# Recommender tower on one core: swapped halves of 32 fields copied by ScalarE instead of by DMAs of the sync engine

## The chip, the cores and the metric

One Trainium2 chip, one of its cores, one launch. The metric is the device time in microseconds (us) of that core. Three runs of the kernel before gave 430.05, 430.13 and 431.86 us, a median of 430.13.

## The reference, cut to what matters

```python
e = jnp.stack([tbl_f[ids[:, f]] for f in range(32)], axis=1)      # (1024, 32, 64), float32
p, q = e[:, ids_x, :], e[:, ids_y, :]                              # all 496 pairs x < y
z = einsum('bpj,bpj->bp', einsum('bpi,pij->bpj', p, w), q)         # w: (496, 64, 64)
h = concatenate([z, dense_ctx], axis=1)                            # 496 + 16 features
h = maximum(h @ W_top1 + b_top1, 0)                                # 512
h = maximum(h @ W_top2 + b_top2, 0)                                # 256
y = h @ W_top3                                                     # (1024, 1)
```

For every example of the batch, 32 embedding rows are looked up; each pair of fields (x, y) gives one number, the row of x times a 64 x 64 matrix of the pair, times the row of y. The 496 numbers and 16 dense values go through a small network.

## The kernel before

**Layout.** Everything is float32 with the batch in the free dimension. `xs` holds the looked-up rows transposed: one slot is a couple of fields, the first field in partitions 0 to 63 and the second in 64 to 127. The batch is cut into five stages of 128, 128, 256, 256 and 256 columns (`STAGES`, L31); call the first two narrow and the others wide. Each stage runs 31 steps, numbered k = 0 to 30 (`all_steps`, L73). A step multiplies four duos of weight tiles with `xs` (L520) into `pbuf`, a ring of three buffers of PSUM, in two units in a wide stage and one in a narrow one.

**Groups and steps.** Four fields are a group g = 0 to 7, two couples 2g and 2g+1. Group g has g "fold" steps, so they stand at k = 0 (g = 1), 1 and 2 (g = 2), 3 to 5, 7 to 10, 11 to 15, 16 to 21 and 23 to 29. VectorE multiplies their products with `quarters` (L443): the group's rows cut in quarters of 32 partitions and each spread to its place. The pairs inside groups stand in three "plain" steps, k = 6, 22 and 30. VectorE multiplies these by L458, with two slots of `xs` or with a copy of them whose halves are put in other places, `special`. Step 6 needs specials of groups 0, 1 and 2, step 22 of 3, 4 and 5, step 30 of 6 and 7.

**Where the pieces come from.** GpSimd issues 256 indirect DMAs that gather rows of the tables into `rows` (L350), a ring of 32 chunks; a gather waits on `transposed` until its chunk is free. At a step named in `BUNDLES` (L34: step, first couple, number of couples; a negative step lies in the stage before) TensorE transposes a bundle into `tps`, the one PSUM bank for that (L502). ScalarE then copies it to `xs` (L370) and copies its quarters, eight small ACTIVATEs a group (L384). TensorE may use `tps` again once `x_ready` and `quarters_copied` of all earlier bundles are there (`bank_is_free`, L488). During stage 3 the network of the first 512 columns runs in `tps` too (L554 to L566, `MLP_AT`), with ScalarE's relus (L398 to L402).

**Specials.** The sync engine (SP) issues them: `load_specials` (L289) waits for `x_ready` of the last couple it needs and for `drained` of the plain step that used the tile last, then issues four DMAs a group from `xs` to `special` (L307), 12, 12 and 8 of them at SP's steps 3, 14 and 27 (`SWAPPED_AT`, L66). The same queue carries the weights, 256 KB a step, eight steps ahead (`load_weights`, L283); a load waits until TensorE has finished the step that used its slot.

**Sums.** `sum_step` (L524) adds the products of a step over partitions by matmuls into `zacc` (L547), 8 matmuls for a folded step and 16 for another. `SUMS_AT` (L42) says after which step of the main loop which sums run: `(25, 18)` is, after step 25, the sums up to and without step 18. After every eighth step ScalarE copies `zacc` to `zs` (`keep_block`, L388), and the first sum of the next eight waits for it. `FOLDS_AT` (L52) says where VectorE adds halves of products (L467); in the last stage GpSimd does that for 25 of the steps (L357), after its last gather.

**Order.** Each engine runs its own program in order. In ScalarE's loop a step first handles the bundles of that step, then relus, then `keep_block`:

```python
for k in range(STEPS):
    for b in bundles_at(s, k):
        copy_bundle(b)
    ...
    for t, n in sums_after(s, k):
        if n % BLOCK == BLOCK - 1:
            keep_block(t, n // BLOCK)
```

Of the kernel before, what the change touches and what calls it, by code (L numbers as in the profile page):

```python
# [5 lines left out]
FIELDS, EMBED, BATCH, DENSE = 32, 64, 1024, 16  # L6
PAIRS = FIELDS * (FIELDS - 1) // 2
P = 128
# [13 lines left out]
RING = 36 * COLS  # L22
W_RING = 8
W_FIRST = 3
ROWS_RING = 32
XS_RING = 32
Q_RING = 8
SPECIALS = 3
MLP_GROUPS = 7

STAGES = ((0, 128), (128, 128), (256, 256), (512, 256), (768, 256))  # L31
# [1 line left out]

BUNDLES = (  # L34
# [5 lines left out]
)  # L40

SUMS_AT = (  # L42
# [16 lines left out]
)  # L59
FOLDED = [[k for of in plan.values() for k in of] for plan in FOLDS_AT]  # L60
# [1 line left out]
POOL_FOLDED = (  # L62
    0, 1, 2, 3, 4, 7, 8, 10, 11, 12, 13, 14, 15, 16, 17, 18, 20, 21, 23, 24, 25, 26, 27, 28, 29
)

SWAPPED_AT = {6: 3, 22: 14, 30: 27}  # L66

MLP_STAGE, MLP_AT = 3, (4, 6, 12, 19, 20, 22, 29)
LAST = len(STAGES) - 1
# [45 lines left out]

def specials_of(k):
    return [duo[2][1] for duo in STEPS_OF[k] if duo[2][0] == "special"]


def parts(s):  # L120
# [73 lines left out]
def x_slot(s, j):  # L194
    return (COUPLES * s + j) % XS_RING
# [6 lines left out]
def build(nc, out, ids, tables, wtiles, wtop1, btop1, wtop2, btop2, wtop3, dense_rows, eye, ones, ones4):  # L202
# [4 lines left out]
    with ctx:  # L207
        def sb(name, shape, dt=f32):
            return ctx.enter_context(nc.sbuf_tensor(name, shape, dt))
# [4 lines left out]
        def sem(name):  # L214
            return ctx.enter_context(nc.semaphore(name))
# [3 lines left out]
        xs = sb("xs", [P, XS_RING, WIDE])  # L219

        quarters = sb("quarters", [P, Q_RING, 2, WIDE])
        special = sb("special", [P, SPECIALS, 2, WIDE])
        weights = sb("weights", [P, W_RING, STEP * P])
        prod = sb("prod", [P, RING])
        zs = sb("zs", [P, BLOCKS, BATCH])
# [25 lines left out]
        transposed = sem("transposed")  # L251
        x_ready = sem("x_ready")
        quarters_copied = sem("quarters_copied")
        special_loaded = sem("special_loaded")
        products = sem("products")
        drained = sem("drained")
        folded = sem("folded")
# [23 lines left out]
        @block.sync  # L281
        def _(sp):
            def load_weights(b):  # L283
                if b >= W_RING:

                    sp.wait_ge(products, units_before(*divmod(b - W_RING + 1, STEPS)))
                sp.dma_start(weights[:, b % W_RING, :], wtiles[b % STEPS]).then_inc(weights_loaded[b % W_RING], 16)

            def load_specials(s, k):  # L289
                cols = STAGES[s][1]  # L290
                sp.wait_ge(x_ready, bundles_with(s, 2 * max(specials_of(k)) + 1))

                before = [n for n in SWAPPED_AT if n < k]
                if before:
                    sp.wait_ge(drained, units_before(s, max(before) + 1))
                elif s:
                    sp.wait_ge(drained, units_before(s - 1, max(SWAPPED_AT) + 1))
                lower, upper = slice(0, EMBED), slice(EMBED, P)
                for n, g in enumerate(specials_of(k)):
                    first, second = xs[:, x_slot(s, 2 * g), 0:cols], xs[:, x_slot(s, 2 * g + 1), 0:cols]  # L300
                    if g % 2 == 0:
                        pieces = ((first, upper), (second, upper)), ((first, lower), (second, upper))
                    else:
                        pieces = ((second, lower), (first, upper)), ((first, lower), (second, lower))
                    for f in range(2):
                        for to, (of, half) in zip((lower, upper), pieces[f]):
                            sp.dma_start(special[to, n, f, 0:cols], of[half, :]).then_inc(special_loaded, 16)  # L307

            sp.dma_start(idx[:, 0:2 * COUPLES], ids[:, 0:2 * COUPLES]).then_inc(first_ids_loaded, 16)
            load_weights(0)  # L310
            sp.dma_start(ident[:], eye).then_inc(consts_loaded, 16)
            sp.dma_start(window[:], ones).then_inc(consts_loaded, 16)
            sp.dma_start(window4[:], ones4).then_inc(consts_loaded, 16)
            sp.dma_start(idx[:, 2 * COUPLES:], ids[:, 2 * COUPLES:]).then_inc(ids_loaded, 16)
            for b in range(1, W_FIRST):
                load_weights(b)
            for s in range(len(STAGES)):
                for k in range(STEPS):
                    for plain, at in SWAPPED_AT.items():
                        if at == k:  # L320
                            load_specials(s, plain)
                    now = STEPS * s + k
                    for b in range(W_FIRST if now == 0 else now + W_RING - 1, now + W_RING):
                        if b < STEPS * len(STAGES):
                            load_weights(b)
                    if now == DENSE_LOADED_AT:
                        sp.dma_start(dense[:], dense_rows).then_inc(dense_loaded, 16)
                    if now == MLP_LOADED_AT:
                        for to, of in ((wt1, wtop1), (wt2, wtop2), (wt3, wtop3), (b1, btop1), (b2, btop2)):
                            sp.dma_start(to[:], of).then_inc(mlp_loaded, 16)  # L330
            for h in range(HALVES):
                sp.wait_ge(relu_done, MLP_GROUPS * (h + 1))
                sp.dma_start(out[:, h * COLS:(h + 1) * COLS], ys(h)).then_inc(y_stored, 16)
            sp.wait_ge(y_stored, 16 * HALVES)
# [26 lines left out]
        def _(act):  # L361
            def copy_bundle(b):
                _, s, first, couples = ALL_BUNDLES[b]
                cols, slot = STAGES[s][1], x_slot(s, first)
                act.wait_ge(transposed, b + 1)
                if COUPLES * s + first >= XS_RING:

                    act.wait_ge(drained, units_before((COUPLES * s + first - XS_RING) // COUPLES + 1))
                of = tps[:, 0:couples * cols].rearrange("p (n c) -> p n c", c=cols)
                nc.scalar.activation(xs[:, slot:slot + couples, 0:cols], of, ACT.Copy).then_inc(x_ready, 1)  # L370
                for j in range(first, first + couples, 2):
                    if j:
                        copy_quarters(s, j // 2, tps[:, (j - first) * cols:(j - first + 2) * cols])

            def copy_quarters(s, g, of):
                number, cols = (GROUPS - 1) * s + g - 1, STAGES[s][1]
# [45 lines left out]
        def _(dve):  # L422
            def multiply_unit(s, k, u):
# [6 lines left out]
                if kind == "fold":  # L430

                    number_of = (GROUPS - 1) * s + g - 1
                    at = number_of % Q_RING
                    dve.wait_ge(quarters_copied, number_of + 1)
                    if n == 1:
                        to, of = to.rearrange("p (t c) -> p t c", c=cols), buffer(number)[:, :, 0:cols]
                        q = quarters[:, at, part:part + 1, 0:cols].to_broadcast([P, 2, cols])
                    else:

                        to = to.rearrange("p (t h c) -> p t h c", h=2, c=cols)  # L440
                        of = buffer(number).rearrange("p b c -> p (b c)").rearrange("p (t h c) -> p t h c", h=2, c=cols)
                        q = quarters[:, at:at + 1, :, 0:cols].to_broadcast([P, n, 2, cols])
                    done = nc.vector.tensor_tensor(to, of, q, ALU.mult)  # L443
                else:
                    to = to.rearrange("p (t h c) -> p t h c", h=n, c=cols)
                    for h in range(n):
                        duo = n * u + h
                        kind, g, other = STEPS_OF[k][duo][2]
                        if kind == "special":
                            dve.wait_ge(special_loaded, 16 * 4 * (GROUPS * s + sum(  # L450
                                len(specials_of(of)) for of in SWAPPED_AT if of <= k)))
                            q = special[:, specials_of(k).index(g), :, 0:cols]
                        else:
                            dve.wait_ge(x_ready, bundles_with(s, other))
                            one, two = x_slot(s, g), x_slot(s, other)
                            q = xs[:, one:two + 1:two - one, 0:cols]
                        of = buffer(number)[:, :, h * cols:(h + 1) * cols]
                        done = nc.vector.tensor_tensor(to[:, :, h, :], of, q, ALU.mult)  # L458
# [243 lines left out]
```

## Time and profile before

| what | value |
|---|---|
| median of three runs | 430.13 us |
| time of the profiled execution | 432.47 us |
| span of that execution in the trace | 430.7 us |
| granted clock of TensorE, mean, 1.0 is full | 0.996 |
| TensorE (PE) busy | 399.8 us, 93% |
| VectorE (DVE) busy | 332.1 us, 77% |
| GpSimd (POOL) busy | 306.8 us, 71% |
| ScalarE (ACT) busy | 125.0 us, 29% |
| DMA traffic | 60.52 MB, mean 141 GB/s |

The span is what the trace covers; the time of the execution has 1.8 us more around it. The profiled execution took 2.3 us more than the median. Busy shares are averages over five stages; which engine sets the pace has to be read stage by stage, from the idle time of the engine that is nearly full and from what ended each idle stretch.

### The profile page before, as it was taken

The page shows a single profiled execution, that of the slowest core. Times are in us where ns is not written, and L with a number is a line of the kernel's source. Part 1 is how long each engine was busy: PE and PEld are TensorE (multiplying, and loading weights), DVE is VectorE, ACT ScalarE, POOL GpSimd, SP SyncE. Part 2 cuts the span into 40 slices and gives each one's busy share as a digit, 9 for nine tenths or more (in the row PEclk, how much of TensorE's full clock was granted, in tenths as well). Part 3 has the DMA queues.
Part 4 walks back from the last instruction along what each step waited for, and adds up shares of the span by engine and source line. Part 5 has one row for each costly group of instructions (what it writes and reads, how often), then busy time and mean ns, then how long its engine had stood idle before and what let it go on. Part 6 is the DMA issues. An engine that isn't in the chain of part 4 may idle for free.

```text
span 430.7 us, 11302 instructions
## 1 busy us (share of the span) xinstructions
PE 399.8 (93%) x4672; PEld 288.3 (67%) x4672; DVE 332.1 (77%) x369; ACT 125.0 (29%) x346; POOL 306.8 (71%) x285
## 2 busy tenths in 40 slices
PE   0777979979999999999999999999999999999997
PEld 0576868978977776766766666655667767767542
DVE  0168664886988789999988989997989988999400
ACT  1344330624063314210642303311336333000021
POOL 5777777777777777777777777777778658959400
PEclk9999999989999999999999999999999999999999
DMA  7349575585865854545646434623544534531000
GB/s 224 86 130 286 136 253 168 131 271 135 266 204 137 288 156 117 183 123 145 154 127 151 118 103 103 188 62 93 142 126 128 166 99 111 168 113 29 2 0 0
DMA packets 44951, 60.52 MB, mean 141 GB/s; under 512 B 10083, under 2 KB 20579, under 8 KB 44773
## 3 DMA queue, kind: packets, MB, share of 16 engines
q1 hardware_dynamic: 36708, 51.41, 39.1%
q0 software_dynamic: 8192, 8.40, 10.2%
q8 instruction: 37, 0.61, 0.6%
q14 instruction: 14, 0.11, 0.1%
HBM read 51.38 MB, written 0.00 MB: 119 GB/s over the span
## 4 chain that ended last, share of the span: by engine, by line
PE 80%; issue 4%; DVE 4%; POOL 3%; DMA 3%; ACT 3%; SPq 2%; DVEq 0%
PE pbuf L520 47%; PE zacc L547 19%; PE tps L502 4%; POOL rows L350 3%; PE pbuf L554 3%; DVE prod L443 3%; PE tps L554 3%; PE tps L560 2%; SPq L307 2%; PE pbuf L560 2%; ACT quarters L384 2%; DMA weights<-wtiles_d 1%; DVE prod L467 1%; PE tps L566 1%; DMA special<-xs 1%
## 5 line engine op out<-in xcount | busy, mean ns | idle before, releaser
L443 DVE TENSOR_TENSOR prod<-pbuf,quarters 128x1024 f32<-128x1024 f32 x224 | 259.4, 1216 | 63.0 <-PE pbuf L520 34.7
L350 POOL DMA_INDIRECT rows<-tbl_d,idx x256 | 248.1, 969 | 80.2 <-issue 77.2
L520 PE MATMUL pbuf<-xs,weights 64*128 64x256 f32 (+1 forms) x2480 | 247.5, 350 | 5.5 <-DVE prod L458 3.0
L520 PEld LDWEIGHTS pbuf<-xs,weights 64*128 64x128 f32 x2480 | 201.3, 193 | 49.1 <-issue 29.6
L547 PE MATMUL zacc<-prod,window 128*32 128x256 f32 (+1 forms) x1960 | 93.4, 332 | 3.8 <-ACT zs L390 2.8
L384 ACT ACTIVATE quarters<-tps 32x256 f32<-32x256 f32 (+1 forms) x280 | 92.6, 331 | 2.9
L547 PEld LDWEIGHTS zacc<-prod,window 128*32 128x32 f32 x1960 | 55.3, 109 | 35.9 <-issue 11.9
L357 POOL TENSOR_TENSOR prod<-prod 128x1024 f32<-128x1024 f32 x25 | 58.5, 2368 | 16.1 <-DVE prod L443 16.0
L370 ACT ACTIVATE xs<-tps 128x512 f32<-128x512 f32 (+1 forms) x36 | 19.8, 551 | 131.8 <-PE tps L502 125.3
L467 DVE TENSOR_TENSOR prod<-prod 128x512 f32<-128x512 f32 (+1 forms) x80 | 45.7, 621 | 0.2
L502 PE MATMUL tps<-ident,rows 128*128 128x128 f32 x128 | 22.7, 296 | 18.5 <-DMA rows<-tbl_d,idx 15.7
L390 ACT ACTIVATE zs<-zacc 128x256 f32<-128x256 f32 (+1 forms) x15 | 5.1, 341 | 101.4 <-PE zacc L547 101.4
L502 PEld LDWEIGHTS tps<-ident,rows 128*128 128x128 f32 x128 | 13.7, 145 | 28.6 <-issue 27.7
L458 DVE TENSOR_TENSOR prod<-pbuf,special 128x512 f32<-128x512 f32 (+1 forms) x40 | 21.8, 576 | 4.8 <-PE pbuf L520 2.5
L554 PE MATMUL tps<-zs,wt 128*128 128x512 f32 x32 | 14.8, 604 | 0.0
L554 PE MATMUL pbuf<-zs,wt 128*128 128x512 f32 x32 | 14.3, 599 | 0.0
L458 DVE TENSOR_TENSOR prod<-pbuf,xs 128x512 f32<-128x512 f32 (+1 forms) x20 | 11.5, 576 | 3.3 <-PE pbuf L520 3.3
L554 PEld LDWEIGHTS pbuf<-zs,wt 128*128 128x128 f32 x32 | 5.9, 190 | 7.5 <-issue 7.5
L398 ACT ACTIVATE h1s<-tps,b 128x512 f32<-128x512 f32 x4 | 2.8, 688 | 27.1 <-PE tps L554 27.1
L554 PEld LDWEIGHTS tps<-zs,wt 128*128 128x128 f32 x32 | 5.7, 189 | 7.2 <-issue 7.2
L398 ACT ACTIVATE h1s<-pbuf,b 128x512 f32<-128x512 f32 x4 | 2.7, 687 | 19.0 <-PE pbuf L554 19.0
L560 PE MATMUL tps<-h1s,wt 128*128 128x512 f32 x16 | 7.4, 605 | 0.0
(14 smaller groups left out, 24.7 us busy)
## 6 DMA issues: line engine op xcount, KB each, us to landing
weights<-wtiles_d SPq DMA_DIRECT2D x155, 256.0 KB
special<-xs SPq DMA_DIRECT2D x96, 64.0 KB
rows<-tbl_d,idx POOLq DMA_INDIRECT x256, 2.7
special<-xs SPq DMA_DIRECT2D x64, 32.0 KB
wt<-wtop_d SPq DMA_DIRECT2D x1, 1024.0 KB
dense<-dense_d SPq DMA_DIRECT2D x1, 512.0 KB
wt<-wtop_d SPq DMA_DIRECT2D x1, 512.0 KB
idx<-ids_d SPq DMA_DIRECT2D x1, 112.0 KB, 2.8
```

The source lines that it names most:

```text
L350: pool.indirect_dma_start(rows[:, c % ROWS_RING, f * EMBED:(f + 1) * EMBED], None, tables[2 * j + f], bass.IndirectOffsetOnAxis(ap=idx[:, ...
L357: nc.gpsimd.tensor_tensor(both[:, :, 0, :], both[:, :, 0, :], both[:, :, 1, :], ALU.add).then_inc(pool_folded, 1)
L370: nc.scalar.activation(xs[:, slot:slot + couples, 0:cols], of, ACT.Copy).then_inc(x_ready, 1)
L384: done = nc.scalar.activation(quarters[PART * n:PART * (n + 1), number % Q_RING, part, 0:cols], of[at:at + PART, n // 2 * cols:(n // 2 + 1 ...
L443: done = nc.vector.tensor_tensor(to, of, q, ALU.mult)
L458: done = nc.vector.tensor_tensor(to[:, :, h, :], of, q, ALU.mult)
L467: nc.vector.tensor_tensor(both[:, :, 0, :], both[:, :, 0, :], both[:, :, 1, :], ALU.add).then_inc(folded, 1)
L502: done = nc.tensor.transpose(tps[:, c * P:(c + 1) * P], rows[:, (start + c) % ROWS_RING, :], ident[:])
L520: done = nc.tensor.matmul(to[:, n, :], weights[a:a + EMBED, b % W_RING, duo * P:(duo + 1) * P], xs[a:a + EMBED, x_slot(s, i // 2), 0:cols] ...
L547: done = nc.tensor.matmul(zacc[32 * g:32 * (g + 1), 0:cols], ones_at, products_at(s, k, at, 1), start=(n == 0 and part == 0), stop=((n == ...
L554: done = nc.tensor.matmul(bank, wt1[:, kb, m * P:(m + 1) * P], zs[:, kb, h * COLS:(h + 1) * COLS], start=(kb == 0), stop=(kb == BLOCKS - 1))
L560: done = nc.tensor.matmul(bank, wt2[:, kb, m * P:(m + 1) * P], h1s[:, kb, :], start=(kb == 0), stop=(kb == H1 // P - 1))
```

## The change

ScalarE makes the copies in `special`. The tile gets room for all eight groups (from 3 to 8 slots of 2 KB a partition), `rows` goes from 32 to 27 chunks (16 to 13.5 KB a partition) and `quarters` from 8 to 6 slots (16 to 12 KB). `copy_special` runs for each group of a bundle after the bundle's quarters: four ACTIVATEs of 64 partitions by the stage's columns, from SBUF to SBUF, after two waits, on ScalarE's own `x_ready` and on `drained` of the step of the stage before that used the slot. VectorE waits for `special_copied` instead of `special_loaded`, and SP loses `load_specials` with its waits. The first bundle of stage 1 moves from step -6 to -5 (step 26 of stage 0), the sums of stage 0 after step 25 end at 16 instead of 18, and in stage 3 the folds of steps 15 to 21 come in the order of their numbers.

```diff
-ROWS_RING = 32
+ROWS_RING = 27
 XS_RING = 32
-Q_RING = 8
-SPECIALS = 3
+Q_RING = 6
...
-    ((-6, 0, 4), (1, 4, 4), (6, 8, 4), (14, 12, 4)),
+    ((-5, 0, 4), (1, 4, 4), (6, 8, 4), (14, 12, 4)),
...
-    ((16, 8), (23, 14), (25, 18), (29, 26), (33, 31)),
+    ((16, 8), (23, 14), (25, 16), (29, 26), (33, 31)),
...
-    {1: (0,), 2: (2,), 4: (3, 4), 8: (7, 8), 11: (9, 10, 11), 12: (12,), 17: (14, 16, 17), 18: (18,), 19: (15, 19),
-     21: (21,), 22: (20,), 25: (23, 25), 28: (27,), 30: (28,)},
+    {1: (0,), 2: (2,), 4: (3, 4), 8: (7, 8), 11: (9, 10, 11), 12: (12,), 17: (14, 15, 16), 18: (17,), 19: (18, 19),
+     21: (20,), 22: (21,), 25: (23, 25), 28: (27,), 30: (28,)},
...
-SWAPPED_AT = {6: 3, 22: 14, 30: 27}
...
+def plain_step(g):
+    return [k for k in range(STEPS) if g in specials_of(k)][0]
...
-        special = sb("special", [P, SPECIALS, 2, WIDE])
+        special = sb("special", [P, GROUPS, 2, WIDE])
...
-            def load_specials(s, k):
-                cols = STAGES[s][1]
-                sp.wait_ge(x_ready, bundles_with(s, 2 * max(specials_of(k)) + 1))
...
-                            sp.dma_start(special[to, n, f, 0:cols], of[half, :]).then_inc(special_loaded, 16)
...
-                    for plain, at in SWAPPED_AT.items():
-                        if at == k:
-                            load_specials(s, plain)
...
                         copy_quarters(s, j // 2, tps[:, (j - first) * cols:(j - first + 2) * cols])
+                for j in range(first, first + couples, 2):
+                    copy_special(s, j // 2)
+
+            def copy_special(s, g):
+
+                cols = STAGES[s][1]
+                act.wait_ge(x_ready, bundles_with(s, 2 * g))
+                if s:
+
+                    act.wait_ge(drained, units_before(s - 1, plain_step(g) + 1))
+                lower, upper = slice(0, EMBED), slice(EMBED, P)
+                first, second = xs[:, x_slot(s, 2 * g), 0:cols], xs[:, x_slot(s, 2 * g + 1), 0:cols]
+                to = special[:, g, :, 0:cols]
+                if g % 2 == 0:
+                    nc.scalar.activation(to[lower, 0, :], first[upper, :], ACT.Copy)
+                    nc.scalar.activation(to[upper, 0, :], second[upper, :], ACT.Copy)
+                    nc.scalar.activation(to[lower, 1, :], first[lower, :], ACT.Copy)
+                    done = nc.scalar.activation(to[upper, 1, :], second[upper, :], ACT.Copy)
+                else:
...
+                done.then_inc(special_copied, 1)
...
-                            dve.wait_ge(special_loaded, 16 * 4 * (GROUPS * s + sum(
-                                len(specials_of(of)) for of in SWAPPED_AT if of <= k)))
-                            q = special[:, specials_of(k).index(g), :, 0:cols]
+                            dve.wait_ge(special_copied, GROUPS * s + g + 1)
+                            q = special[:, g, :, 0:cols]
```

## Rows read from the trace of the kernel before

**Rows 1.** The stretches view: us, then each engine's busy time (instructions), clock, DMA.

```profile
75.00:100.00 25.00, 21.98 (x429) 20.48 (x426) 19.19 (x26) 9.56 (x34) 18.90 (x21) 0.93 0.66 195
150.00:200.00 50.00, 49.91 (x524) 35.07 (x522) 46.47 (x47) 11.81 (x30) 38.11 (x40) 1.00 0.55 149
```

**Rows 2.** Timeline of TensorE: start us, us, instructions, idle before and its releaser.

```profile
24.26 0.66 PE L502 MATMUL tps<-ident,rows 128*128 128x128 f32 x2 [2.30 <-DMA rows<-tbl_d,idx]
...
36.20 0.41 PE L502 MATMUL tps<-ident,rows 128*128 128x128 f32 x2 [1.73 <-issue]
...
55.96 1.16 PE L520 MATMUL pbuf<-xs,weights 64*128 64x128 f32 x16 [1.34 <-DMA weights<-wtiles_d]
...
64.75 1.08 PE L547 MATMUL zacc<-prod,window 128*32 128x128 f32 x32 [1.09 <-ACT zs L390]
...
89.67 6.36 PE L520 MATMUL pbuf<-xs,weights 64*128 64x128 f32 x80 [2.59 <-DVE prod L458]
...
111.77 5.07 PE L520 MATMUL pbuf<-xs,weights 64*128 64x128 f32 x80
```

**Rows 3.** The stretches view around 90 us, columns as in rows 1.

```profile
90.00:91.00 1.00, 1.00 (x16) 1.00 (x14) 1.00 (x2) 0.00 (x0) 0.69 (x2) 0.59 0.92 244
91.00:92.00 1.00, 1.00 (x14) 1.00 (x13) 1.00 (x2) 0.00 (x0) 0.76 (x1) 0.50 0.97 356
```

**Rows 4.** Timeline of SP, the queue that issues weights and specials.

```profile
27.99 6.84 SPq L287 DMA_DIRECT2D weights<-wtiles_d  x8
...
39.98 8.71 SPq L307 DMA_DIRECT2D special<-xs  x12
48.73 8.76 SPq L287 DMA_DIRECT2D weights<-wtiles_d  x11
...
77.84 8.36 SPq L307 DMA_DIRECT2D special<-xs  x12
```

**Rows 5.** Timeline of VectorE, the steps around two of those stalls.

```profile
37.76 1.23 DVE L443 TENSOR_TENSOR prod<-pbuf,quarters 128x1024 f32<-128x1024 f32 x1 [0.74 <-PE pbuf L520]
39.25 6.88 DVE L443 TENSOR_TENSOR prod<-pbuf,quarters 128x1024 f32<-128x1024 f32 x6 [0.27 <-ACT quarters L384]
...
88.11 0.76 DVE L458 TENSOR_TENSOR prod<-pbuf,special 128x256 f32<-128x256 f32 x2 [2.33 <-DMA special<-xs]
```

**Rows 6.** Timeline of GpSimd: the last gather of the bundle transposed at 36.20.

```profile
31.79 0.95 POOL L350 DMA_INDIRECT rows<-tbl_d,idx  x1 [0.31 <-issue]
```

**Rows 7.** Indirect DMAs of line 350: microseconds to landing.

```profile
DMA to landing us min/median/max: 2.4/2.7/5.3
```

**Rows 8.** Timeline of ScalarE: sixteen narrow and eight wide quarters, and gaps ahead.

```profile
84.09 0.60 ACT L370 ACTIVATE xs<-tps 128x512 f32<-128x512 f32 x1 [2.80 <-issue]
84.58 4.47 ACT L384 ACTIVATE quarters<-tps 32x128 f32<-32x128 f32 x16
...
224.49 0.60 ACT L370 ACTIVATE xs<-tps 128x512 f32<-128x512 f32 x1 [1.25 <-PE tps L502]
224.98 3.07 ACT L384 ACTIVATE quarters<-tps 32x256 f32<-32x256 f32 x8
```

**Rows 9.** TensorE in stage 3: the products, then the network's first group.

```profile
224.38 3.72 PE L520 MATMUL pbuf<-xs,weights 64*128 64x256 f32 x32
228.14 3.67 PE L554 MATMUL tps<-zs,wt 128*128 128x512 f32 x8
```

**Rows 10.** TensorE's transposes of two later bundles.

```profile
223.79 0.66 PE L502 MATMUL tps<-ident,rows 128*128 128x128 f32 x4
...
298.71 0.66 PE L502 MATMUL tps<-ident,rows 128*128 128x128 f32 x4
```

**Rows 11.** Timeline of GpSimd: two gathers, and two folds of stage 4.

```profile
214.06 0.95 POOL L350 DMA_INDIRECT rows<-tbl_d,idx  x1 [0.30 <-issue]
...
313.43 0.95 POOL L350 DMA_INDIRECT rows<-tbl_d,idx  x1 [0.30 <-PE tps L502]
...
345.77 4.69 POOL L357 TENSOR_TENSOR prod<-prod 128x1024 f32<-128x1024 f32 x2 [5.26 <-DVE prod L443]
```

More of the change, by code:

```diff
@@ L253, in build @@
         quarters_copied = sem("quarters_copied")
-        special_loaded = sem("special_loaded")
+        special_copied = sem("special_copied")
         products = sem("products")
@@ L287, in load_weights @@
                 sp.dma_start(weights[:, b % W_RING, :], wtiles[b % STEPS]).then_inc(weights_loaded[b % W_RING], 16)
-            def load_specials(s, k):
-                cols = STAGES[s][1]
-                sp.wait_ge(x_ready, bundles_with(s, 2 * max(specials_of(k)) + 1))
[L293 to L306, printed above, removed]
-                            sp.dma_start(special[to, n, f, 0:cols], of[half, :]).then_inc(special_loaded, 16)
             sp.dma_start(idx[:, 0:2 * COUPLES], ids[:, 0:2 * COUPLES]).then_inc(first_ids_loaded, 16)
@@ L373, in copy_bundle @@
                         copy_quarters(s, j // 2, tps[:, (j - first) * cols:(j - first + 2) * cols])
+                for j in range(first, first + couples, 2):
[14 more added lines that the diff above has]
+                else:
+                    nc.scalar.activation(to[lower, 0, :], second[lower, :], ACT.Copy)
+                    nc.scalar.activation(to[upper, 0, :], first[upper, :], ACT.Copy)
+                    nc.scalar.activation(to[lower, 1, :], first[lower, :], ACT.Copy)
+                    done = nc.scalar.activation(to[upper, 1, :], second[lower, :], ACT.Copy)
+                done.then_inc(special_copied, 1)
             def copy_quarters(s, g, of):
```

## The prediction, made before the changed kernel was built or run

> **What bounds the kernel now.** First the stretches. From 150 us on TensorE is busy 49.9 of 50 us while VectorE is at 46.5 and ScalarE at 11.8; the stretch from 75 to 100 us has only 22.0 of 25 and a granted clock of 0.93 [rows 1]. So TensorE sets the pace, and what can be won is its idle time. The span of 430.7 less its 399.8 busy leaves 30.9 us. In the timeline of TensorE, 16.2 of these lie before 24.26, where it waits for the first gathers, and 2.2 behind its last matmul. Some 12 are left, nearly all before 90 us. Four stalls make 6.75 of them [rows 2]: 1.73 at 36.20, 1.34 at 55.96, 1.09 at 64.75, 2.59 at 89.67. The other places are under 0.9 each. The reader should ask of each of the four what ended it, and then what would be late next.
>
> **Stall at 89.67, a special.** VectorE stood 2.33 us for the special of step 6 in stage 1 [rows 5], and TensorE ran out of free buffers behind it. SP issued these 12 DMAs from 77.84 in 8.36 us [rows 4]. With the change groups 0 and 1 are copied with the bundle of step -5, and group 2 right behind the quarters of its own bundle, which end 2.80 us before 84.09 [rows 8], at 81.3; four narrow copies later it is there, at about 82.4. VectorE wants it at 88.11 - 2.33 = 85.8. What is late next is the quarters of group 4 for step 7: the first eight of those that start at 84.58 end at 86.8 [rows 8], and VectorE, with the four products of step 6 done in 1.3 us, wants them at 87.1. The stall goes whole, with 0.3 us to spare: **-2.6**.
>
> **The clock behind it.** After that pause TensorE was granted 0.59 and then 0.50 of its clock, the lower of its levels, 1.2 GHz [rows 3]; 80 matmuls took 6.36 us where 80 of the same form took 5.07 at the full 2.4 GHz [rows 2]. Without the pause: **-1.3**.
>
> **Stall at 55.96, a weight.** SP issued specials from 39.98 to 48.7, and eleven loads of weights that had been due stood behind them and went out together [rows 4]; TensorE waited for one. Without specials in the queue each load goes out when its slot is free. 256 KB per step of 2 to 3 us is some 100 GB/s: **-1.3**.
>
> **Stall at 36.20, a gather.** The last gather of this bundle was issued at 31.79 [rows 6]; with the median landing of 2.7 us it would be there at 34.5, when TensorE stopped. It seems to have taken up to 4.4, within the greatest landing time of 5.3 [rows 7]; the row names no releaser, but the other things this transpose waits for were there. At that time eight loads of weights, held back while SP issued twelve specials, filled the DMA engines [rows 4]. Spread out they should not. VectorE is next: it has 0.74 + 0.27 = 1.0 us of slack ahead of 39.25 and then six steps without a gap [rows 5]. So not 1.7, but **-1.0**, with 0 as the other end, if weight loads in any order delay the gather.
>
> **Stall at 64.75, an order.** After step 25 TensorE sums up to step 17, and the sum of step 16 waits until ScalarE has copied `zacc`; ScalarE had the bundle of the same step ahead of it, a copy to `xs` and eight quarters of 2.21 us together. The change puts that bundle one step later and ends these sums at 16, so the copy of `zacc` goes first and nobody sums behind it: **-1.1**. Left at -6 with the specials of two groups behind the quarters it would have cost over 2 us more, so this part is also the remedy for the new work. The sums moved to step 29 are the same number; a ring of 18 narrow steps for products has room, as step 29 overwrites step 11.
>
> **The new work on ScalarE.** 5 stages x 8 groups x 4 = 160 copies. No ACTIVATE of the trace reads SBUF. The nearest rows are the quarters: sixteen narrow ones in 4.47 us, 0.28 each, and eight wide in 3.07, 0.384 each [rows 8]. Half as many partitions as here, but the copy of 128 partitions to `xs` shows that a row's length and not its height counts: 512 columns in 0.60 [rows 8]. So 64 x 0.28 + 96 x 0.384 = 54.8 us, which takes ScalarE from 125 to 180 of 430. The lower end is 0.2 a copy (the difference of 128 columns between the two forms is 0.11, the rest a fixed part that might be smaller), the upper is that 0.60; I take the quarters, the same operation and length. The Trainium skill (ScalarE: Activation LUTs, section What ACT_TABLE_LOAD costs) gives an ACTIVATE with immediate scale and bias 186 ns plus 0.833 ns a column, less about 93 ns of overlap back to back; by that a wide copy starts every 306 ns and a narrow one every 200, an estimate of 42 us in all. The quarters of this trace don't agree, they stand at 384 and 280.
>
> What counts is where the 1.1 us (narrow) or 1.5 us (wide) of a group, and 0.1 or so for its waits, don't fit into the gap behind the quarters. Most gaps in ScalarE's timeline are 2.5 to 12 us. The one ahead of 224.49 is 1.25 [rows 8], and eight more are from 0.8 to 2. There the next bundle's copy to `xs` is 0.3 to 0.9 late, but its products are a step or more away. Only behind 224.49 is someone close: the quarters end at 228.05 and the network's first group starts at 228.14, 0.04 after TensorE's products [rows 9]. **+0.5** for this and its like. Cover gone, the nine would cost up to 5. The waits of `copy_special` cost nothing: `x_ready` is long there behind eight quarters, and `drained` asks for a step of the stage before; for groups 0 to 2 that is step 6, when the earliest bundle is at step 21.
>
> **Smaller rings.** Slot for slot: a gather would have to wait for a bundle 27 chunks back. The tightest case in the whole trace is the gather at 313.43 [rows 11], which would need the transposes at 298.71 [rows 10]: 14 us too early to bind. Quarters wait for the group six back, at the latest one whose last step is a good 10 steps past. The SP loses 160 issues, the folds of stage 3 keep their number per step, 8.2 MB of traffic go. All zero.
>
> **What caps the gain.** Gathers run at GpSimd's own pace and don't get faster. The smallest distance later on is at 223.79 [rows 10]: the last gather for it was issued at 214.06 [rows 11] and would land 2.7 us later, at 216.8, so 7.0 us before it is used. GpSimd's folds of stage 4 start behind the last gather, but it stood 5.26 us before its sixth [rows 11], so they have time.
>
> **Sum.** 2.6 + 1.3 + 1.3 + 1.0 + 1.1 = 7.3, just over that cap, less 0.5: 6.8 us. On the profiled execution's 432.47 that is 425.7; on the median, 430.13, it is 423.3. The profiled one was 2.3 longer than the median, and if that lay in these stalls (two of them hang on DMAs), the median has less to win. I take the middle: **424.5**.
>
> **Rivals.**
> A, forecast: 422 to 428. Chance 0.72.
> B, the stalls only change their names: the gather at 36.20 stays, the special is replaced by the wait for group 4's quarters (1 us late instead of 0.3 early, if a narrow copy takes 0.45), the clock still drops, and the copies cost 2 instead of 0.5. Left are 1.1 + 1.3 + 1.5 of gain less 2 or so: 428 to 430. For it: ScalarE had only 2.8 us between its bundles at 81 us, where two groups of copies need 2.2. Against it: by the nearest rows they do fit. Chance 0.17.
> C, slower: ScalarE is in order, and the copies stand ahead of the next bundle, on which `tps`, and with it TensorE, waits. The point is a copy's price: at 0.75 wide and 0.55 narrow, twice the quarters' rate, a group takes 3.0 or 2.2 us, and the nine short gaps are overrun by 15 us in sum. If all reached TensorE the time would be 430.1 - 6.8 + 15 = 438; it decides against the change from about 9 us of new stalls, a wide copy of some 0.65. For it speaks that an SBUF operand is not in the trace; against it that the 512 columns take only 0.60. Chance 0.08. The Trainium skill (Perfetto Trace Analysis, section Tensor Engine Instruction) says ScalarE is a strict FIFO, so nothing passes a copy that waits; the 1.09 us at 64.75, where a copy of `zacc` stood behind quarters, agrees.
> D, much better than the cap, below 422: the many small waits of stages 0 and 1 go too, as the queue of weights is smooth. Chance 0.03.
>
> **Range and chances.** 0.5%, 2.15 us, is about what a measurement can tell from no change: the borders are 427.98 and 432.28. A is faster; B is the same; C is slower for most of its part. With D: faster 0.75, same 0.17, slower 0.08. The range reaches from the cap with a little of D, 421.8, to the middle of B, 429.0.
>
> **What would show it.** Right: no wait of VectorE for a special in stage 1, no dip of the clock near 90 us, no wait of TensorE for weights, none for the copy of `zacc` before the sum of step 16; a landing near 2.7 us for the gathers around 32 us; ScalarE at about 180 us with copies of 0.28 and 0.38; TensorE's busy time lower by about 1.3, all else idle time. Wrong: copies over 0.5 us; a wait of GpSimd for `transposed` of more than the few tenths of now; TensorE waiting at its transposes of stage 2 or 3 for gathers (the cap reached early); a dip of the clock elsewhere.

## The result, and the profile after

Twenty runs of each gave 431.94 us before and 429.27 after, a ratio of 0.9943 with a 95% interval from 0.9925 to 0.9962: 2.7 us or 0.6% faster, where 5.6 were forecast, and 0.3 above the forecast range. The three runs known at the forecast, 430.13, were a low draw of the kernel before, whose twenty reach from 429.7 to 434.1. The span of the profiled execution went from 430.7 to 427.3.

First the page of the changed kernel (busy us, share, instructions; then the granted clock in 40 slices):

```profile
PE 400.5 (94%) x4672; PEld 288.7 (68%) x4672; DVE 331.5 (78%) x369; ACT 184.5 (43%) x506; POOL 306.1 (72%) x285
...
PEclk9959999999999899999999999999999999999999
```

TensorE's busy time is 0.7 us more than before; its idle time fell by 4.1 us, from 30.9 to 26.8. ScalarE has 59.5 us more. Where the idle time went is seen in the timeline of TensorE, which answers to [rows 2]:

```profile
34.92 0.41 PE L503 MATMUL tps<-ident,rows 128*128 128x128 f32 x2
...
50.00 3.89 PE L521 MATMUL pbuf<-xs,weights 64*128 64x128 f32 x64
...
82.83 5.69 PE L521 MATMUL pbuf<-xs,weights 64*128 64x128 f32 x80 [0.16 <-DVE prod L459]
...
132.25 2.80 PE L548 MATMUL zacc<-prod,window 128*32 128x256 f32 x48 [0.27 <-DVE zs L474]
137.65 0.63 PE L503 MATMUL tps<-ident,rows 128*128 128x128 f32 x4 [2.61 <-issue]
138.21 5.41 PE L521 MATMUL pbuf<-xs,weights 64*128 64x256 f32 x32
143.55 1.93 PE L548 MATMUL zacc<-prod,window 128*32 128x256 f32 x32
...
224.88 3.67 PE L555 MATMUL tps<-zs,wt 128*128 128x512 f32 x8 [0.54 <-issue]
```

The four stalls of before are gone: nothing ahead of 34.92 and 50.00, nothing for the sum of step 16, 0.16 where 2.59 stood. Against the same transposes of before TensorE gets ahead, and then loses half of it at one place:

| transposes of stage, couples | before, us | after, us | ahead by |
|---|---|---|---|
| 1, 4 to 7 | 75.62 | 71.21 | 4.4 |
| 1, 12 to 15 | 100.24 | 92.19 | 8.1 |
| 2, 6 and 7 | 133.21 | 125.16 | 8.1 |
| 2, 8 and 9 | 143.02 | 137.65 | 5.4 |
| 2, 10 and 11 | 159.16 | 155.45 | 3.7 |

The new stall is 2.61 us at 137.65. The products behind it took 5.41 us for 32 matmuls where the same form takes 3.7 otherwise. The stretches view shows why, with the granted clock third from the end:

```profile
132.00:134.00 2.00, 1.75 (x33) 1.31 (x37) 2.00 (x3) 0.00 (x0) 1.68 (x2) 1.00 1.01 401
134.00:136.00 2.00, 1.04 (x20) 0.44 (x12) 0.36 (x1) 0.00 (x0) 1.39 (x3) 1.00 0.97 355
136.00:138.00 2.00, 0.35 (x3) 0.38 (x4) 0.00 (x0) 0.00 (x0) 1.54 (x2) 1.00 0.61 180
138.00:140.00 2.00, 2.00 (x16) 1.59 (x16) 0.61 (x1) 1.65 (x5) 1.54 (x2) 0.80 0.19 38
140.00:142.00 2.00, 2.00 (x12) 1.68 (x10) 1.52 (x2) 1.93 (x6) 1.39 (x3) 0.50 0.10 24
```

The DMA engines are full from 132 to 136 us, and behind the pause the clock falls to 0.50, the level of 1.2 GHz. What filled them stands in the timeline of SP, and what it did to the gathers in the landing times of line 328 from 130 to 136 us:

```profile
129.88 1.38 SPq L308 DMA_DIRECT2D wt<-wtop_d  x3
131.31 1.03 SPq L308 DMA_DIRECT2D b<-btop_d  x2
```

```profile
DMA to landing us min/median/max: 4.8/5.7/5.9
```

These are the loads of the network's weights, 1.5 MB, which SP issues at step 66 (`MLP_LOADED_AT`). The last gather for the bundle was issued at 131.88, and 5.7 us later is 137.6, when TensorE could go on. Before the change SP issued them at 142.49, seven us after the gather of that bundle should have landed, and right behind twelve specials:

```profile
133.75 7.57 SPq L307 DMA_DIRECT2D special<-xs  x12
141.37 1.08 SPq L287 DMA_DIRECT2D weights<-wtiles_d  x2
142.49 1.39 SPq L330 DMA_DIRECT2D wt<-wtop_d  x3
```

They are now 12.6 us earlier. SP's place in its program follows TensorE, as its loads of weights wait for TensorE's steps, while the gathers follow GpSimd's own pace; so 8.1 us of it are TensorE's lead. The other 4.5 are the specials that had stood ahead of the loads in the same queue. The run e3_after_old_order below shows that part: TensorE is there only 1.4 us ahead of the kernel before (131.83 against 133.21), and SP issues the loads at 136.55, 5.9 us earlier. With the lead alone they would have gone out at about 134.4 (142.49 - 8.1, an estimate), when the gather issued at 131.88 would have been landing at its usual 2.4 us. Both parts of the change together moved the loads in front of the gather; no run separates them at this place.

The new work of ScalarE by form (mean ns of one), one line of `copy_special`, and its timeline in stages 0 and 2:

```profile
L371 ACT ACTIVATE special<-xs 64x256 f32<-64x256 f32 x12 | 5.0, 417 | 0.3
```

```profile
12.85 0.31 ACT L366 ACTIVATE special<-xs 64x128 f32<-64x128 f32 x1
13.17 0.31 ACT L367 ACTIVATE special<-xs 64x128 f32<-64x128 f32 x1
...
118.70 0.41 ACT L374 ACTIVATE special<-xs 64x256 f32<-64x256 f32 x1
119.13 0.60 ACT L348 ACTIVATE xs<-tps 128x512 f32<-128x512 f32 x1
```

A copy starts every 0.32 us (narrow) or 0.43 (wide), and at 119.13 the copy to `xs` follows without a gap, where 0.81 us of idle time had been.

### The profile page after: what moved, and what is told of

Same layout as the page of the kernel before. It is cut to its first block, busy times and chain, and to the rows that moved or that the text cites. A ratio compares the mean times of both kernels' runs of the same rounds, so it can differ in the third digit from the quotient of the medians.

```text
span 427.3 us, 11320 instructions
## 1 busy us (share of the span) xinstructions
PE 400.5 (94%) x4672; PEld 288.7 (68%) x4672; DVE 331.5 (78%) x369; ACT 184.5 (43%) x506; POOL 306.1 (72%) x285
## 4 chain that ended last, share of the span: by engine, by line
PE 84%; DVE 5%; issue 5%; POOL 3%; ACT 2%; DMA 1%; DVEq 0%
PE pbuf L521 50%; PE zacc L548 20%; PE tps L503 4%; POOL rows L328 3%; PE pbuf L555 3%; DVE prod L445 3%; PE tps L555 3%; PE tps L561 2%; PE pbuf L561 2%; ACT quarters L386 2%; DVE prod L468 1%; PE tps L567 1%; DVE prod L459 1%; DMA rows<-tbl_d,idx 1%; DMA idx<-ids_d 0%
## 5 line engine op out<-in xcount | busy, mean ns | idle before, releaser
L335 POOL TENSOR_TENSOR prod<-prod 128x1024 f32<-128x1024 f32 x25 | 58.4, 2369 | 13.6 <-DVE prod L445 13.5
L371 ACT ACTIVATE special<-xs 64x256 f32<-64x256 f32 (+1 forms) x20 | 7.5, 374 | 0.5
```

The costliest lines, as they stand in the source:

```text
L335: nc.gpsimd.tensor_tensor(both[:, :, 0, :], both[:, :, 0, :], both[:, :, 1, :], ALU.add).then_inc(pool_folded, 1)
```

## The experiments

Theory **T1**: the moves of the prediction are worth what it said, and the loads of the network meet a gather that has nothing to spare. **T2**: GpSimd's own pace caps the gain, whatever the traffic. In all runs below "before" is the kernel before on the same chip.

### The loads of the network nine steps later

```diff
-DENSE_LOADED_AT, MLP_LOADED_AT = 10, 66
+DENSE_LOADED_AT, MLP_LOADED_AT = 10, 75
```

> The changed kernel with the five loads of the network's weights (1.5 MB) issued 9 steps later, at step 75 instead of 66. Theory T1: TensorE was 8 us ahead at 125 us, and these loads, now issued at 129.9 us, held up the gathers (5.7 us to landing), which cost 2.6 us of waiting at 137.65 and 1.7 us of half clock behind it. Then both go; the next gather that is short is the one transposed at 220, which has 3.3 us to spare, so the time falls by 3 to 4 us, to 425.5 to 426.5. Theory T2, the wait is GpSimd's own pace of gathers and no traffic: nothing changes, 429.3.

Measured: 425.71 us (425.20 to 426.12), ratio to before 0.9844 (0.9797 to 0.9892), 3.6 us under the changed kernel as T1 said. A repeat of the same kernel:

> The kernel of e1_after_mlp75 once more, on the chip of the run beside it: 425.7 within 0.7 us, with no execution above 427, since no pause of TensorE over 1 us is left behind 35 us after which its clock could fall.

It gave 425.90 (425.86 to 426.27), ratio 0.9877 (0.9861 to 0.9894). Landing times from 130 to 136 us, and the transposes of couples 8 and 9 in stages 2 and 3 in its timeline:

```profile
DMA to landing us min/median/max: 2.4/2.4/3.3
```

```profile
134.71 0.66 PE L503 MATMUL tps<-ident,rows 128*128 128x128 f32 x4
...
216.53 0.63 PE L503 MATMUL tps<-ident,rows 128*128 128x128 f32 x4 [1.03 <-issue]
```

The gathers land in 2.4 us again, the wait and the dip of the clock are gone, and TensorE is 8.3 us ahead at that bundle. At 216.53 comes the cap that the prediction named for 223.79, one us of it. In the trace of the repeat these two places have waits of 0.31 us (at 135.03) and 1.39 us (at 217.18): the gathers have next to nothing to spare even without the loads. T2 falls as the cause at 137 us; the wait at 216 us is of its kind.

The same edit on the kernel before:

> The kernel before with the same later loads of the network's weights. T1: before the change these loads were issued at 142.5 us, when the gather of that stretch had long landed, so moving them brings nothing: within 0.5 us of before. If these loads cost time in any kernel, it gains as the changed one does.

431.51 us, ratio 0.9987 (0.9955 to 1.0018): nothing, as T1 said.

### The loads earlier: steps 52 and 62

```diff
-DENSE_LOADED_AT, MLP_LOADED_AT = 10, 66
+DENSE_LOADED_AT, MLP_LOADED_AT = 10, 52
```

> The changed kernel with the network's loads at step 52, about 101 us, 14 steps earlier than its 66. The gathers of that stretch have over 8 us to spare. T1, these loads cost time only where they meet a gather that is short: as fast as at step 75, 425.7 within 0.7. If only later is better, because the loads compete with the weights of the narrow stages, 428 or more.

> The changed kernel with the network's loads at step 62, about 120 us, just ahead of the gather issued at 121.9 whose chunks are transposed at 125.2, with 0.6 us to spare. T1: that gather lands up to 3 us late, TensorE waits 2 to 3 us near 125 us, and sometimes loses some of its clock behind it: 427.5 to 430. If the collision at step 66 was one of its own, 425.7.

At step 52: 426.08 us (425.26 to 426.40), ratio 0.9855 (0.9799 to 0.9911). At step 62: 429.33 us (427.33 to 430.88), ratio 0.9939 (0.9910 to 0.9968). So it is no matter of later or earlier. The loads are free 14 steps ahead and 9 behind, and cost 3.6 us at 62 and at 66. The timeline of TensorE with the loads at step 62:

```profile
117.22 0.63 PE L503 MATMUL tps<-ident,rows 128*128 128x128 f32 x4 [0.87 <-ACT quarters L386]
...
129.16 1.08 PE L503 MATMUL tps<-ident,rows 128*128 128x128 f32 x4 [4.24 <-issue]
130.17 5.61 PE L521 MATMUL pbuf<-xs,weights 64*128 64x256 f32 x32
```

The wait has moved one bundle ahead, 4.24 us of it and again 5.6 instead of 3.7 us behind it. The last gather of this bundle was issued at 122.43. The gathers of a bundle count up one semaphore as their parts land, and the trace has its last record at 129.07, 6.6 us later and just before the transposes at 129.16: the whole wait is that gather. The trace is that of the slowest of ten executions, 430.88 us.

### The parts of the change

The order of stage 0, taken out of the changed kernel and put alone into the one before:

```diff
-    ((-5, 0, 4), (1, 4, 4), (6, 8, 4), (14, 12, 4)),
+    ((-6, 0, 4), (1, 4, 4), (6, 8, 4), (14, 12, 4)),
...
-    ((16, 8), (23, 14), (25, 16), (29, 26), (33, 31)),
+    ((16, 8), (23, 14), (25, 18), (29, 26), (33, 31)),
```

> The changed kernel with the old places of the first bundle of stage 1 (step -6) and of the sums of stage 0 (to 18 after step 25). By the prediction the copy of zacc then stands behind quarters and the copies of two groups: about 1.1 + 2.6 = 3.7 us of waiting near 64 us. T1: the later wait for a gather at 137.65 takes most of that in, as TensorE comes there later and the gather does not: the total is within 1 us of the changed kernel. T2': what is lost early stays lost, total 3.5 us over the changed kernel.

> The kernel before with only the new places of that bundle and of those sums. Expected: the wait of 1.09 us before the sum of step 16 goes and nothing else, 1.0 to 1.2 us under before. If stage 0 is limited by something else there, no change.

Out of the changed kernel: 431.53 us, 2.3 over it and no faster than before (0.9977, 0.9945 to 1.0009). Alone in the one before: 429.61, ratio 0.9954 (0.9919 to 0.9990), 1.8 us where 1.1 were expected. The row for the first:

```profile
64.52 1.93 PE L548 MATMUL zacc<-prod,window 128*32 128x128 f32 x32 [3.67 <-ACT zs L392]
```

3.67 us of waiting for the copy of `zacc`, just the 3.7 expected, and behind it half clock: 32 sums in 1.93 us instead of 1.08, 64 products in 5.49 instead of 3.84. At the transposes of couples 6 and 7 of stage 2 (131.83) this kernel is 6.7 us behind the changed one. At the next bundle (141.64) it is 4.0 behind, since it has no wait there, and 2.3 when the changed kernel has its clock back; 2.3 is also the difference of the medians. Both theories' numbers missed, 1 us and 3.5. Neither had counted the 2.5 us of clock near 64 us; that the later collision takes in a lead is T1's mechanism, and these traces show it.

The rings and the order of folds alone:

```diff
-ROWS_RING = 32
+ROWS_RING = 27
...
-Q_RING = 8
+Q_RING = 6
```

> The kernel before with the rings of the changed one (27 chunks of rows, 6 slots of quarters) and its order of folds in stage 3. Forecast: no change, within 0.5 us of before, and GpSimd waits for transposes no more than the 0.6 us of before. If the rings bind, GpSimd waits microseconds and the time is over before.

431.08 us, ratio 0.9983 (0.9949 to 1.0016); GpSimd waited 0.9 us for transposes in 3 places. Nothing, as forecast.

The kernel before with the new order and the later loads, so that only the place of the special copies (and the rings) is left between it and e1_after_mlp75:

> The kernel before, specials by DMAs of SP, with the new order in stage 0 and the network's loads at step 75. Against e1_after_mlp75 it differs by where the specials are copied, and by the rings. T1: without the collision the move of the specials to ScalarE is worth what the stalls at 36, 56 and 90 us held, 4 us, so this one stands at 429.5 to 430.5. If e1 gained from the later loads for a reason that has nothing to do with the gathers, this one gains too and stands near 427.

430.67 us, ratio 0.9977 (0.9944 to 1.0010). The move of the copies is worth 430.67 - 425.71 = 5.0 us where nothing collides. The twelve executions of the slower one reach from 428.2 to 433.0, so this is known to about a microsecond.

Both at once: the changed kernel with the loads at step 75, and with the old DMAs issued too in the narrow stages, into space nobody reads. ScalarE and SP wait for these DMAs too, but only a stage later or more.

```diff
+                        if at == k and s < 2:
+                            load_specials(s, plain)
...
+                            sp.dma_start(wt1[to, n, f * WIDE:f * WIDE + cols], of[half, :]).then_inc(spare_loaded, 16)
```

> The changed kernel with the network's loads at step 75, and in stages 0 and 1 SP issues the old DMAs as well, with their waits, into space that nobody reads (the copies of ScalarE stay those that are used). So the queue of weights is blocked as before, and VectorE never waits for these DMAs. By the forecast the blocked queue held the stalls at 36 and 56 us, 2.3 us, and the late special the one at 90 us with its clock, 3.9: this one then stands 2 to 3 us over 425.7, at 427.7 to 428.7. If the queue is harmless, 425.7; if it carries all, 430.

430.15 us (428.06 to 433.04), ratio 0.9963 (0.9930 to 0.9997): 4.4 over 425.71, twice what was expected of the queue. Timeline of TensorE:

```profile
36.51 0.41 PE L533 MATMUL tps<-ident,rows 128*128 128x128 f32 x2 [2.17 <-issue]
...
60.54 1.07 PE L578 MATMUL zacc<-prod,window 128*32 128x128 f32 x30 [1.85 <-issue]
...
89.06 1.16 PE L551 MATMUL pbuf<-xs,weights 64*128 64x128 f32 x16 [0.16 <-DVE prod L489]
91.11 2.06 PE L551 MATMUL pbuf<-xs,weights 64*128 64x128 f32 x32 [0.89 <-DMA weights<-wtiles_d]
```

The special is no longer late (0.16 at 89.06), but two microseconds further on a weight is, by 0.89. By the medians a blocked queue of weights and its traffic carry 4.4 of the 5.0 us that the move is worth. The prediction had it the other way round, 2.3 for the queue and 3.9 for the special. That the late special only stood where a weight would have held TensorE up a moment later is a reading of this one trace, and of the slowest execution of ten (433.04); the stall of 1.85 us at 60.54 lies inside a run of sums and has no releaser in the trace. How much belongs to the queue's order and how much to the traffic isn't separated.

### What the copies cost where they stand, and elsewhere

Without the copies (network's loads at step 75):

```diff
-                for j in range(first, first + couples, 2):
-                    copy_special(s, j // 2)
...
-                            dve.wait_ge(special_copied, GROUPS * s + g + 1)
...
+            nc.vector.memset(special[:], 0.0)
```

> The changed kernel with the network's loads at step 75 (425.7 us in the run e1_after_mlp75) and without the 160 copies of ScalarE: the tile special is set to zero once by VectorE in the idle start, and VectorE doesn't wait for it. The specials' part of the result is left out. If the copies are off the path, as forecast (0.5 us in all), it is within 0.7 us of 425.7. If ScalarE's order holds TensorE up, it is 2 us or more faster.

425.34 us (425.24 to 425.49) against 425.71 and 425.90: 160 copies and 59.5 us of ScalarE cost 0.4 to 0.6 us, which is within the spread of single executions. The forecast was 0.5.

The copies ahead of the quarters:

```diff
+                for j in range(first, first + couples, 2):
+                    copy_special(s, j // 2)
                 for j in range(first, first + couples, 2):
                     if j:
                         copy_quarters(s, j // 2, tps[:, (j - first) * cols:(j - first + 2) * cols])
-                for j in range(first, first + couples, 2):
-                    copy_special(s, j // 2)
```

> The changed kernel with the network's loads at step 75 and the four copies of a group ahead of its quarters instead of behind them. Their place is what hides them: every quarter is then 1.3 us (narrow) or 1.7 us (wide) later, and TensorE's next transposes and VectorE's next fold step wait for the quarters. By the theory that the copies cost nothing only where they stand, this costs 4 to 9 us against 425.7; if ScalarE has room anywhere, under 1 us.

453.31 us, ratio 1.0533 (1.0479 to 1.0587), 27.6 over e1_after_mlp75: three times the worst that was expected. Its view of waits:

```profile
DVE prod L445 <- PE pbuf L521: 41.2, 29, 3.3
DVE prod L445 <- ACT quarters L386: 40.7, 9, 19.9
...
PE tps L503 <- ACT quarters L386: 13.6, 7, 2.7
```

TensorE waits 13.6 us in 7 places for quarters, where it is 1.1 in 2 in the changed kernel, and VectorE 40.7 instead of 27. Against e1_after_mlp75 TensorE has 20.6 us more idle time (451.7 - 405.8 against 423.3 - 398.0) and 7.8 us more busy time for the same matmuls; its granted clock is 0.97, 0.93 and 0.97 in the stretches from 50 to 100, 100 to 150 and 200 to 250 us. The same copies cost 0.5 us behind the quarters and 27 ahead of them.

### One bundle of stage 3 later

```diff
-    ((-6, 0, 2), (-4, 2, 2), (-2, 4, 2), (1, 6, 2), (2, 8, 2), (8, 10, 2), (13, 12, 2), (16, 14, 2)),
+    ((-6, 0, 2), (-4, 2, 2), (-2, 4, 2), (1, 6, 2), (4, 8, 2), (8, 10, 2), (13, 12, 2), (16, 14, 2)),
...
-MLP_STAGE, MLP_AT = 3, (4, 6, 12, 19, 20, 22, 29)
+MLP_STAGE, MLP_AT = 3, (6, 7, 12, 19, 20, 22, 29)
```

> The changed kernel with the network's loads at step 75, the bundle of couples 8 and 9 of stage 3 at step 4 instead of 2, and the first two groups of the network at steps 6 and 7 instead of 4 and 6. In the profile of e1_after_mlp75 the transposes at 216.53 wait 1.03 us for a gather, the only wait over 0.9 behind 35 us. T1: that wait goes, 424.6 to 425.2. If the gathers cap the gain elsewhere, or the network's groups now wait for quarters, 425.7 or more.

426.37 us (425.69 to 427.47), ratio 0.9881 (0.9833 to 0.9929): no gain on 425.71, where 424.6 to 425.2 were expected. The wait for the gather is gone, and this stands in its place:

```profile
222.10 3.40 PE L521 MATMUL pbuf<-xs,weights 64*128 64x256 f32 x24 [0.68 <-DVE prod L445]
```

The fastest kernel of the study is e1_after_mlp75, 1.2 to 1.6% under before by its two ratios and 0.8% under the changed one.

## Why the prediction missed, point by point

- **What bounds, and the four stalls**: right. All four went, and by 92 us TensorE was 8.1 us ahead, where the sum had 7.3. The reading that the gather before 36.20 took up to 4.4 us to land holds: the last semaphore record of that bundle stands at 36.12, 4.3 us behind its issue.
- **The cap**: this is the step that failed. It took the 7.0 us at 223.79 as the smallest distance and 2.7 us as every gather's landing time. It forgot that SP's other DMAs move too, with a lead of TensorE and with the specials gone from ahead of them: "The SP loses 160 issues ... All zero" put this at nothing and left out the 1.5 MB of step 66. They went out 12.6 us earlier, 8.1 for the lead and 4.5 for the specials, came to stand ahead of a gather and made its landing 5.7 us. Price: 2.61 us of waiting and 1.7 of clock in the profile, 3.6 us by the medians (429.27 - 425.71). With the loads elsewhere the kernel stands at 425.7 to 425.9, inside the forecast's case A. Two of the signs that the prediction had named for being wrong came at this place: TensorE waiting at its transposes of stage 2 for a gather, and a dip of the clock elsewhere.
- **The clock behind the stall at 90 us**, -1.3: mis-sized. The 80 matmuls that took 6.36 us take 5.69 in the changed kernel at full clock, not the 5.07 of another place, since here TensorE goes at the pace at which VectorE empties `pbuf`: VectorE's six steps from 82.60 on took 6.87 us without a gap, 1.14 each, and TensorE's five steps of 16 matmuls 5.69, as much. The clock cost 0.7.
- **The gather at 36 us and the weight at 56 us**, together -2.3: the mechanism, weights held back behind specials, is right and was sized too small. The run with both shows 4.4 us for it, give or take a microsecond, and only some 0.6 are left for the late special, sized at 2.6 and 1.3.
- **The order of stage 0**, -1.1: right in its place; the single-part run gives 1.8, its interval reaching from 0.4 to 3.5. That the old order would have cost over 2 us more with the copies is shown: 3.67 in one wait.
- **The copies on ScalarE**: 54.8 us forecast, 59.5 measured, each 0.04 us longer than a quarter of the same length. The trace has a start every 320 and 427 ns. By the Trainium skill (ScalarE: Activation LUTs, section What ACT_TABLE_LOAD costs) it would be 200 and 306, an estimate; the trace does not agree, and decides. The +0.5 at the network's first group is the 0.54 at 224.88.
- **Smaller rings** at zero: right.
- **TensorE's busy time**: forecast 1.3 us lower, measured 0.7 higher. The 0.7 won at 90 us is less than the 1.7 lost at 138.
- **The base**: 430.13, of three runs, stood 1.8 us under the median of twenty. It made the predicted time too low, not the gain too large.
- **The sum**: with the loads elsewhere the gain is 5.1 to 5.7 us by the medians of the two runs, below the 6.8 of the sum and at the 5.6 of the forecast. That is luck in part: the sum had too little for the queue and for the order, and too much for the late special and the clock.
- **Rivals**: B had the right size for a wrong reason; the clock that "still drops" did so at 138 us, behind a new wait. C was in reach only with the copies in another place.

## What to carry to other kernels

When a change lets the bounding engine run ahead, list every transfer whose issue follows that engine, and every transfer that stood behind work which the change takes out of its queue, and lay it against every transfer that follows another clock: a bulk load that was harmless for its place can land on one with no slack. Put such loads where the neighbours have several microseconds to spare; there was free room on both sides. And work added to a half idle engine costs by its place in the queue, not by its sum: 0.5 us behind what others wait for, 27 ahead of it.

## What the runs showed of the hardware

**Gathers and bulk loads share the DMA engines.** Small indirect DMAs issued by GpSimd landed in 2.4 us beside light traffic and in 4.8 to 5.9 beside 1.5 MB issued by SP. The Trainium skill (Trainium Kernel Development and Optimization, section Key Constraints) states that the DMAs of the SP, ScalarE and GpSimd queues run on the same 16 engines and interleave; the trace agrees, with these numbers.

**A pause did not always cost clock.** In e7_before_order_mlp75 TensorE paused for the late special as before, and its clock stayed full (5.68 us for 80 matmuls, against 6.36 in [rows 2]):

```profile
86.43 5.68 PE L520 MATMUL pbuf<-xs,weights 64*128 64x128 f32 x80 [2.04 <-DVE prod L458]
```

The length of the pause alone does not tell: in the trace of e13_mlp75_both the granted clock was 0.69 from 60 to 65 us, behind a pause of 1.85 us, shorter than the 2.04 here. The kernels whose traces have no pause over 1.4 us behind 36 us (e1, e6, e8, e10, e11) kept within 425.2 and 427.5 in 24 executions; the kernel before ranges over 4.5 us in twenty. The clock is only part of that spread. Of the executions of the kernel before that ran beside the experiments, the two with the lowest mean granted clock, 0.98, took 434.0 and 434.4 us, but the seven with a mean of 1.0 took 429.2 to 432.3.

**ScalarE from SBUF.** A copy of 64 partitions from SBUF to SBUF took 0.31 us for 128 columns and 0.415 for 256, against 0.27 and 0.37 for quarters read from PSUM; also where source and target are different partitions.
